# Hybrid attention kernel: one shift per image from a shared key sample, stacked heads in the second attention, and a partial sum joined on GpSimd

**Profile.** One profiled execution on the slowest core, in us unless ns is written; L12 is line 12 of the kernel. 1 busy time (PEld: TensorE's weight loads), 2 busy tenths in 40 slices (PEclk: granted clock), 3 DMA queues, 4 the chain that ended last, 5 costly groups with the idle time before them and its releaser, 6 DMA issues. The chain is left out here.

```text
span 2159.4 us, 87147 instructions
## 1 busy us (share of the span) xinstructions
PE 1926.6 (89%) x34968; PEld 1104.9 (51%) x34968; DVE 1493.2 (69%) x1332; ACT 1543.5 (71%) x2243; POOL 1525.4 (71%) x818
## 2 busy tenths in 40 slices
PE   8499999999999999999999999989999999999666
PEld 4255555555555555555555555555555555555343
DVE  5467767676768677676767677767767676768654
ACT  6377777777777777777777777777877777777330
POOL 0077877777888878787778788877877787878210
PEclk9799999999999999999999999999999999999678
DMA  9701111111110111111111110111111111110365
GB/s 263 234 14 35 53 35 53 35 53 35 42 35 32 35 36 53 35 53 35 53 35 42 35 46 22 46 42 35 53 35 53 35 53 36 42 33 33 132 254 177
DMA packets 51121, 132.77 MB, mean 61 GB/s; under 512 B 10827, under 2 KB 11723, under 8 KB 49931
## 3 DMA queue, kind: packets, MB, share of 16 engines
q1 hardware_dynamic: 50459, 125.86, 19.0%
q10 hardware_dynamic: 240, 0.88, 0.1%
HBM read 77.89 MB, written 38.63 MB: 54 GB/s over the span
## 5 line engine op out<-in xcount | busy, mean ns | idle before, releaser
L619 POOL TENSOR_TENSOR sampled_acc_g<-sampled_acc_g,sampled_probs_g 128x768 f32<-128x768 f32 x672 | 1259.5, 1874 | 205.9 <-ACT sampled_probs_g L574 171.0
L768 DVE TENSOR_REDUCE sampled_acc_v<-sampled_probs_v 128x768 f32<-128x2304 f32 x288 | 809.0, 2809 | 274.3 <-PE sampled_y_ps L466 264.7
L445 PE MATMUL sampled_s_ps<-sampled_q,sampled_k 97*32 97x384 f16 x13840 | 900.0, 335 | 78.4 <-ACT sampled_probs_g L574 60.8
L574 ACT ACTIVATE sampled_probs_g<-sampled_s_ps 128x768 f32<-128x768 f32 x864 | 701.3, 812 | 210.7 <-PE sampled_s_ps L445 182.0
L574 ACT ACTIVATE sampled_probs_v<-sampled_s_ps 128x768 f32<-128x768 f32 x864 | 699.5, 810 | 175.9 <-PE sampled_s_ps L445 144.8
L445 PEld LDWEIGHTS sampled_s_ps<-sampled_q,sampled_k 97*32 97x32 f16 x13840 | 320.0, 97 | 403.4 <-ACT sampled_probs_g L574 199.3
L522 PE MATMUL sampled_y_ps<-sampled_probs_g,sampled_v 128*32 128x192 f32 x6912 | 452.2, 335 | 0.0
L522 PE MATMUL sampled_y_ps<-sampled_probs_v,sampled_v 128*32 128x192 f32 x6912 | 451.8, 336 | 0.0
L619 POOL TENSOR_TENSOR sampled_acc_g<-sampled_probs_g 128x768 f32<-128x768 f32 x96 | 175.3, 1826 | 192.4 <-ACT sampled_probs_g L574 192.4
L522 PEld LDWEIGHTS sampled_y_ps<-sampled_probs_g,sampled_v 128*32 128x32 f32 x6912 | 199.2, 112 | 123.6 <-issue 56.8
L522 PEld LDWEIGHTS sampled_y_ps<-sampled_probs_v,sampled_v 128*32 128x32 f32 x6912 | 199.0, 112 | 102.4 <-issue 29.8
(11 more groups left out here) (157 smaller groups left out, 1436.3 us busy)
## 6 DMA issues: line engine op xcount, KB each, us to landing
t_all<-sampled_t_now SPq DMA_DIRECT2D x17, 576.0 KB, 3.3
sampled_q<-qk_hi SPq DMA_DIRECT2D x66, 144.0 KB, 2.7
sampled_k<-qk_hi SPq DMA_DIRECT2D x66, 144.0 KB, 3.2
sampled_v<-v_scr SPq DMA_DIRECT2D x33, 288.0 KB, 3.8
x_in<-in_x SPq DMA_DIRECT2D x32, 288.0 KB, 4.5
sampled_feat<-in_x SPq DMA_DIRECT2D x32, 288.0 KB, 4.3
x_tok_scr<-sampled_x_tok SPq DMA_DIRECT2D x16, 576.0 KB, 4.9
out<-sampled_f_later SPq DMA_DIRECT2D x32, 288.0 KB, 4.3
```

The lines of the kernel that those rows point to most:

```text
L445: last = nc.tensor.matmul(s_ps[t % 2][g * CI:(g + 1) * CI, b, 0:HALF], k[j][:, kt * P + g * CI:kt * P + (g + 1) * CI], q[j][:, cols], star ...
L574: nc.scalar.activation(probs_of(t).rearrange("p (b i) -> p b i", b=2), s_ps[t % 2][:, :, 0:HALF], ACT.Exp).then_inc(exp_done, 1)
L619: nc.gpsimd.tensor_tensor(acc[:, :], first, probs_of(t), ALU.add).then_inc(add_g, 2 if kt == 3 else 1)
L768: nc.vector.tensor_reduce(acc_v[done % BATCHES][:, :], probs_v[:, low:low + BATCH, :].rearrange("p r i -> p i r"), AX.X, ALU.add).then_inc ...
```

**Timings so far.**

- time, median of 3 runs: 2165.85 us (2163.38 to 2167.11)
- profiled execution, its own time: 2161.14 us
- its span: 2159.4 us
- TensorE (PE) busy: 1926.6 us, 89% of the span
- TensorE weight loads (PEld): 1104.9 us, 51%
- VectorE (DVE): 1493.2 us, 69%
- ScalarE (ACT): 1543.5 us, 71%
- GpSimd (POOL): 1525.4 us, 71%
- mean granted TensorE clock: 0.954
- TensorE idle ahead of the transposes of x_tok (line 407): 41.2 us, ended by VectorE's normalised x_tok
- TensorE idle ahead of the transposes of t_now (line 401): 16.8 us, mostly ended by VectorE's t_now

**Computes.**

```python
q, k, v = proj(features, Wq, bq), proj(features, Wk, bk), proj(features, Wv, bv)   # [16, 2304, 32]
kb = jnp.concatenate([k[:1], k[:-1]]); vb = jnp.concatenate([v[:1], v[:-1]])       # image before
ka = jnp.concatenate([k[1:], k[-1:]]); va = jnp.concatenate([v[1:], v[-1:]])       # image after

def attend(kk, vv):
    f = jnp.einsum('nqd,nkd->nqk', q, kk)
    a = jax.nn.softmax(f, axis=-1)
    y = jnp.einsum('nqk,nkd->nqd', a, vv)
    return z(y)                                    # Wz, bz
x = attend(kb, vb) + attend(ka, va) + features
t = tokens(x)
# linear attention: sum over 8 heads of Q (K^T V), on layer-normed tokens
t = t + L1_attn(ln(t))
t = t + L1_ffn(ln(t))                              # softmax over tokens, top 8 per expert, experts
```

**Patch.**

- One shift per image, for both neighbours: the sample is 32 keys of each neighbour, in a tile of its own (k_sample). Three score units of 6 products of 64 columns and one row unit per image replace two times five units (4, 4, 4, 4 and 2 products of 128 columns) and two row units. The same row is stored to both q tiles.
- The heads of the linear attention are stacked by halves on the 128 partitions: the gram_v unit is two products of 256 columns on two halves of the output partitions instead of one of 512, and the mix is 4 products over 128 rows instead of 8 over 64.
- GpSimd adds VectorE's third part to its own at tile 1 of the next query block (join_last), and the ones products join three parts instead of four, at tile 6 instead of tile 4; the output projection moves from tile 11 to 13. VectorE's first part gets a second buffer, so that its sum no longer waits for the denominators.
- VectorE also keeps the largest reciprocal of a denominator (one more maximum per query block), and the exact attention is done again when a denominator is too small as well.
- The stage-3 units move by some tiles.

```diff
 COLS = HW // 2
-DEN_AT, PROJECT_AT = 4, 11
+DEN_AT, PROJECT_AT = 6, 13
 CHUNK = 384
-SAMPLE = P
+SAMPLE = 64
 DEN_LIMIT = 1e30
+DEN_LOWEST = 1e-6
...
-def attend(nc, a, t_all, sample, worst=None):
+def attend(nc, a, t_all, sample, worst=None, worst_inverse=None):
...
         probs_v = sb("probs_v", [P, 2 * BATCH, SB])
-        acc_v = [sb(f"acc_v{b}", [P, SB]) for b in range(BATCHES)]
+        acc_v = [sb(f"acc_v{b}", [P, SB]) for b in range(BATCHES + 1)]
...
         shift = [sb(f"shift{j}", [P, KT], F16) for j in range(2)]
-        rows = [sb(f"rows{j}", [KT, P], F16) for j in range(2)]
+        rows = [sb(f"rows{j}", [KT, P], F16) for j in range(1 if sample else 2)]
+        k_sample = sb("k_sample", [3 * CI, sample or 1], F16)
...
         LCH = COLS // 4
+        HALF_HEADS = HEADS // 2 * C
...
         w_v2 = sb("w_v2", [P, HEADS * C])
-        qk_t = sb("qk_t", [C, HEADS, 2 * C])
+        qk_t = sb("qk_t", [P, HEADS // 2, 2 * C])
...
         gram = sb("gram", [P, C])
-        gram_v = sb("gram_v", [C, HEADS * C])
+        gram_v = sb("gram_v", [P, HEADS // 2 * C])
...
         s_ready, exp_done, pv_done = sem("s_ready"), sem("exp_done"), sem("pv_done")
-        sum_v, add_g, den_done = sem("sum_v"), sem("add_g"), sem("den_done")
+        sum_v, add_g, joined, den_done = sem("sum_v"), sem("add_g"), sem("joined"), sem("den_done")
...
         z_ready, t_written, t_saved, worst_done = sem("z_ready"), sem("t_written"), sem("t_saved"), sem("worst_done")
-        shift_set, rows_cast = sem("shift_set"), sem("rows_cast")
+        worst_i_done = sem("worst_i_done")
+        shift_set, rows_cast, sample_in = sem("shift_set"), sem("rows_cast"), sem("sample_in")
...
         LOAD = 7 * 16
+        SAMPLE_LOAD = 6 * 16
...
+        def acc_of(sbi, part):
+            return acc_v[BATCHES if part == 0 and sbi % 2 else part]
...
         KEYS = sample or CHUNK
-        score_units = [("score", tuple((t, 0) for t in range(u, min(u + 4, KT)))) for u in range(0, KT, 4)] if sample else \
+        TILES = KT // 3
+        score_units = [("score", tuple((t, 0) for t in range(u, u + TILES))) for u in range(0, KT, TILES)] if sample else \
...
         UNITS = len(shift_units)
+        SHIFT_AT = (74, 80, 86, 92)
         plan = []
-        for j in range(2):
-            for u, (kind, what) in enumerate(shift_units):
-                plan.append((j * PAIR_TILES + 9 + 32 * u // UNITS, kind, (1 - j, u, what), "v"))
-        IN_AT, SUM_AT, CENTRE_AT, SQUARE_AT = (15, 63), (20, 68), (22, 70), (27, 76)
-        VAR_AT, RSTD_AT, NORM_AT, BACK_AT = (34, 83), (39, 88), (42, 93), (46, 98)
+        if sample:
+            plan += [(SHIFT_AT[u], kind, (0, u, what), "v") for u, (kind, what) in enumerate(shift_units)]
+        else:
+            for j in range(2):
+                for u, (kind, what) in enumerate(shift_units):
+                    plan.append((j * PAIR_TILES + 9 + 32 * u // UNITS, kind, (1 - j, u, what), "v"))
+        IN_AT, SUM_AT, CENTRE_AT, SQUARE_AT = (17, 65), (24, 72), (26, 74), (28, 78)
+        VAR_AT, RSTD_AT, NORM_AT, BACK_AT = (34, 84), (38, 89), (42, 94), (49, 98)
...
             plan += [(BACK_AT[r] + 2 * i, "back", (r, i), "a") for i in range(NT // 3)]
-        plan += [(46, "gram", (), "v"), (49, "gram_v", (), "a"), (52, "mix", (), "v")]
-        plan += [(57 + 2 * c, "mixed", (c,), "v") for c in range(NCH)]
+        plan += [(48, "gram", (), "v"), (51, "gram_v", (), "a"), (55, "mix", (), "v")]
+        plan += [(58 + 2 * c, "mixed", (c,), "v") for c in range(NCH)]
...
+            def load_sample(first, second):
+                for g, ki in enumerate((first, second)):
+                    keys = slice(g * (sample // 2), (g + 1) * (sample // 2))
+                    for r, part in enumerate(("qk_hi", "qk_lo", "qk_hi")):
+                        sp.dma_start(k_sample[r * CI:(r + 1) * CI, keys],
+                                     a[part][ki, 0, CI:2 * CI, 0:sample // 2]).then_inc(sample_in, 16)
...
-                sp.wait_ge(rows_cast, casts)
-                sp.dma_start(q[j][3 * CI:3 * CI + 1, :].rearrange("o (t i) -> o t i", i=P), rows[j][:, :]).then_inc(row_in[j], 16)
+                if casts is not None:
+                    sp.wait_ge(rows_cast, casts)
+                sp.dma_start(q[j][3 * CI:3 * CI + 1, :].rearrange("o (t i) -> o t i", i=P),
+                             rows[0 if sample else j][:, :]).then_inc(row_in[j], 16)
...
+                if sample:
+                    store_row(1, None)
                 load_feat(n)
-                store_row(1, n * 2 + 2)
+                if not sample:
+                    store_row(1, n * 2 + 2)
...
                 load_pair(0, next_image, image)
+                if sample:
+                    load_sample(image, next_image if after is None else after)
...
                 sp.dma_start(t_all[:, image, :], t_now[:, :]).then_inc(t_saved, 16)
-                store_row(0, n * 2 + 3)
+                store_row(0, n + 2 if sample else n * 2 + 3)
...
+            if sample:
+                load_sample(0, 1)
...
                     last = nc.tensor.matmul(bank[:, i * KEYS:(i + 1) * KEYS], q[j][0:3 * CI, t * P:(t + 1) * P],
-                                            k[j][0:3 * CI, c * KEYS:(c + 1) * KEYS], start=True, stop=True)
+                                            k_sample[:, :] if sample else k[j][0:3 * CI, c * KEYS:(c + 1) * KEYS],
+                                            start=True, stop=True)
...
                 pe.wait_ge(read_v, n * L_V + (UNITS + upto("gram")))
-                last = nc.tensor.matmul(bank[0:C, :], gram[:, :], w_v2[:, :], start=True, stop=True)
+                for g in range(2):
+                    last = nc.tensor.matmul(bank[g * C:(g + 1) * C, 0:HALF_HEADS], gram[:, :],
+                                            w_v2[:, g * HALF_HEADS:(g + 1) * HALF_HEADS],
+                                            start=True, stop=True, skip_group_check=True)
...
                 pe.wait_ge(read_a, n * L_A + upto_a("gram_v"))
-                for h in range(HEADS):
+                for h in range(HEADS // 2):
                     last = nc.tensor.matmul(bank[:, 0:C], qk_t[:, h, :], gram_v[:, h * C:(h + 1) * C],
-                                            start=h == 0, stop=h == HEADS - 1)
+                                            start=h == 0, stop=h == HEADS // 2 - 1)
...
             m = (sbi - 1) % SBS
-            return m // NSB, m % NSB, y_ps[m % 2], acc_v + [acc_g[m % 2]]
+            return m // NSB, m % NSB, y_ps[m % 2], [acc_of(m, 0), acc_of(m, 1), acc_g[m % 2]]
...
             _, _, bank, acc = before(sbi)
-            pe.wait_ge(sum_v, n * SUM_V + (BATCHES * sbi + 2))
-            pe.wait_ge(add_g, n * ADD_G + (SUMS * sbi + RING // 2))
+            pe.wait_ge(joined, n * SBS + (sbi + 1))
...
                     last = nc.tensor.matmul(bank[g * CI:(g + 1) * CI, QG:2 * QG], ones[:, :], part[:, g * QG:(g + 1) * QG],
-                                            start=i == 0, stop=i == BATCHES, skip_group_check=True)
+                                            start=i == 0, stop=i == BATCHES - 1, skip_group_check=True)
...
             for h in range(HEADS):
-                last = nc.tensor.matmul(y_ps[0][0:C, h * C:(h + 1) * C], w_k[:, h, :], w_q[:, h, :], start=True, stop=True)
+                g, at = divmod(h, HEADS // 2)
+                last = nc.tensor.matmul(y_ps[0][g * C:(g + 1) * C, at * C:(at + 1) * C], w_k[:, h, :], w_q[:, h, :],
+                                        start=True, stop=True, skip_group_check=True)
...
             for g in range(4):
-                nc.tensor.matmul(y_ps[1][g * CI:(g + 1) * CI, 0:QG], ones[:, :], acc_g[1][:, g * QG:(g + 1) * QG],
-                                 start=True, stop=True, skip_group_check=True)
+                last = nc.tensor.matmul(y_ps[1][g * CI:(g + 1) * CI, 0:QG], ones[:, :], acc_g[1][:, g * QG:(g + 1) * QG],
+                                        start=True, stop=True, skip_group_check=True)
+            last.then_inc(den_done, 1)
             pe.wait_ge(loaded[0], LOAD)
+            if sample:
+                pe.wait_ge(sample_in, SAMPLE_LOAD)
...
                         pe.wait_ge(row_in[1 - j], n * 16 + (j + 2) * 16)
+                        if sample and j == 0:
+                            pe.wait_ge(loaded[1], (n + 1) * LOAD)
...
                                 pe.wait_ge(loaded[1 - j], (n + 1 + j) * LOAD)
+                                if sample:
+                                    pe.wait_ge(sample_in, n * SAMPLE_LOAD + 2 * SAMPLE_LOAD)
                             if unit[1] == "row" and unit[2][1] == len(score_units):
-                                pe.wait_ge(shift_set, n * 2 + (j + 2))
+                                pe.wait_ge(shift_set, n + 2 if sample else n * 2 + (j + 2))
...
             else:
-                out, src, func, args = gram_v[:, :], bank[0:C, :], ACT.Copy, {}
```

(34 more changed lines are left out.)

**Outcome.** New time over old: 0.9683, so faster.

The changed kernel took 2097.74 us (median of 4 runs, 2094.25 to 2099.58) beside 2166.48 us for the kernel before: a ratio of 0.9683 (0.9666 to 0.9700), or 69 us less. The forecast was 2062 us, 104 us less, with a range that ended at 2095 us.

What follows compares the result with a forecast made beforehand. TensorE was taken to bound the main loop. Products removed (97 us), row unit and tile breaks (about 5) and transposes (12) gave 114 us off, with 10 us of waits added: 2166 - 114 + 10 = 2062 us, range 2035 to 2095.

Steps and rivals of the forecast that it cites:

- TensorE bounds the loop, so products removed should leave the time: Main loop: TensorE is busy 464.6 of 500 us, so four cuts in its products (37, 36, 16, 8) save 97 us.
- Most of TensorE's idle time is short waits for an exponential, 78.4 us in all ahead of the scores: Steady stretch: most of what TensorE's busy time leaves is short waits for an exponential, 78.4 us in all ahead of scores.
- Three parts instead of four give 37 us for 10 us of waits: Ones products: dropping one of VectorE's three parts saves 37 us; 10 us allowed for TensorE's waits at tile 6.
- GpSimd fall behind where the centring of tokens adds its 2 us: GpSimd, at about 94%, falls behind at the centring; TensorE sometimes waits at tile 6, 10 us allowed.
- The later places of the transposes recover 12 of 58 us: TensorE's transposes: their later places should recover some 12 of the 58 us it stood ahead of them.
- VectorE loses more work than it gains: VectorE: loses more work (shift maxima) than it gains; no size given.
- A late join would be the way to a slower kernel: Join behind VectorE's last sum holds TensorE some 2 us in each of 97 blocks: about 2246 us; slower had chance 0.05.

**Why the direction was right and the size wrong.**

The change made the kernel 69 us faster (2166 to 2098 us), where 104 us were forecast. **The main cause is the second buffer of VectorE's first partial sum: put alone on the kernel before it gave 2089 us beside 2162 us, 74 us less.** The forecast's sum had no term for it beyond 12 us, which it put down to the later places of some units, so the right direction is in good part luck. All the rest, 82 us less work of TensorE, came out at about nothing: with the old places of the stage-3 units it still gives 33 us beyond the buffer, and the new places of those units give 39 us back. (Stage-3 units are the layer norm, the linear attention and the logits of the image before, done at fixed tile numbers of the loop; the change moved most of them by one to four tiles.)

How the buffer acts is seen in the timelines. Before, VectorE could not write its first sum until the ones products had read the last one. It stood there for 265 us in all, and with the buffer alone not at all; its queue is in order, so the normalised tokens behind that sum came late, and TensorE stopped for 2.6 us in each of 16 images ahead of their transposes (41.2 us), and 16.8 us more ahead of the transposes of the attention's output. With the buffer alone TensorE's idle time fell by 57.7 us and its busy time by 15.3 us, of which 7.6 us are the same scores and value products done in less time (1364.9 to 1357.3 us, overlaps counted once). No run took the buffer out of the changed kernel, so what it is worth there is not shown.

Point by point:

- **TensorE bounds the loop, so products removed should leave the time.** This step failed. By the groups' busy times the amounts were right: for a third of VectorE's share of the ones products, the smaller key sample, the mix over heads and the product with the value weights 95 us were measured and 97 forecast. But these groups overlap with their neighbours, and the time in which TensorE did nothing but them fell by only 78 us. Nor do they leave the time one for one. Adding all the rest of the change to the kernel with the buffer, at the old places, took 82 us off TensorE's busy time and put 52 us on its idle time: 29 ahead of the scores, for exponentials, 21 ahead of the transposes of the attention's output, 11 for the join, less 11 that had been left ahead of the transposes of the normalised tokens. In the kernel before TensorE was busy for 93% of a steady stretch and fed by ScalarE at 77% and GpSimd at 80%; with 4% of its work taken away the short waits for exponentials grew from 23 to 51 us (long stops of over 2 us left out).
- **Most of TensorE's idle time is short waits for an exponential, 78.4 us in all ahead of the scores.** Misread: 44 us of them were 16 long stops, one per image where a pass of the loop ends or begins, and 35 us short waits. The other 16 long stops, ahead of the transposes of the normalised tokens, were the time to be had.
- **Three parts instead of four give 37 us for 10 us of waits.** The three-part products save 30 us. The join (GpSimd adding VectorE's third part, so that three parts are left) gives nothing net: on the kernel before, buffer and join took 0.9653 of the time and the buffer alone 0.9656. In the changed kernel it costs 16 us: without it the kernel takes 0.9608 of the time before, with it 0.9683. With the squares three tiles later it gains 12 us (0.9619 with it, 0.9673 without). The forecast did see GpSimd fall behind where the centring of tokens adds its 2 us, but looked for the price at the ones products. The terms missed are not the wait there (21 us) but GpSimd's lateness at the centring of tokens, and what that does to the clock.
- **The later places of the transposes recover 12 of 58 us.** The step failed in both halves. 51 us of those waits went, but by the buffer: alone, with no unit moved, it removed 47 us of the 58, and with the join all. The new places do shorten one wait, that ahead of the transposes of the attention's output (7.4 us, and 21.0 with the old places), but on the whole they are a loss: they left two tiles between the centring on GpSimd and ScalarE's squares, where there had been five. ScalarE stood 50.8 us for GpSimd there, TensorE stopped for 3.2 us once per image, and so the stop that the buffer had removed was back under another name (32 stops of over 2 us before, 32 after, 16 with the buffer alone).
- **The granted clock had no term in the sum.** The deficit of the clock, which is the sum of 10 us times (1 - granted clock) over the windows from 130 to 1920 us, rose from 37 to 65 us. The same scores and value products kept TensorE busy for 1376.5 us after and 1364.9 before, overlaps counted once. It is the stops, not the density: without the join, on as dense a stream, they took 1346.8 us with 16 stops of over 2 us and a deficit of 28 us; with the squares moved three tiles the deficit fell to 31 us and TensorE's busy time by 20 us, while the products stayed the same. Their number alone does not tell it, as there were 32 before too. Those averaged 2.65 us and eight of them left the clock at its higher level (2.4 GHz); the 32 after averaged 2.95 us and none past 130 us did. From there to the end of the loop the array stood at its lower level (1.2 GHz) for 79 us before and 130 us after. The Trainium skill, in "TensorE: Matmul & The Clock Gate", section "What's actually happening", says that a monitor sets the array's clock by how busy it has lately been. The trace agrees: after the 3.2 us stop the granted clock was 0.70 for 10 us.
- **VectorE loses more work than it gains.** Wrong: its busy time rose from 1493 to 1547 us. The maxima fell from 104 to 28 us, but the new maximum of the reciprocals took 95 us and an addition of two blocks of y went from 34 to 77 us.
- **A late join would be the way to a slower kernel.** It did not come to that: the join waited 20.9 us in all for VectorE's sum, and TensorE 21.3 us for the join, where 2 us in each of 97 blocks would have been 194.

Moving the squares alone by three tiles removed the long stop and the clock's loss but gained only 14 us: later tokens made the gram product wait for 25.6 us. It takes the whole old set of places to gain 39.

What stays open is why the short waits for exponentials grow when the stream gets shorter (in the changed kernel they are 20 us, as its long stops stand in their place). GpSimd's load is not needed for it: they were 23 us with the buffer alone and 26 us with the join added to it, but 65 and 50 us in the two kernels without the join, where GpSimd is busy for 1528 us as in the kernel before. ScalarE's load was the same in all, 1529 to 1544 us, and no run lightened it. Nor did any run take out VectorE's new maximum of the reciprocals (95 us of work), which may be part of the 21 us ahead of the transposes of the attention's output: VectorE ended those waits. The shared key sample and the stacked heads were never run by themselves.

**What to carry to other kernels.**

Before costing a change by what it removes from the busy engine, look for what it does to in-order queues beside it: a buffer that lets one VectorE sum start without waiting was worth more here than 82 us less of matrix products. When work is moved onto an engine that stands at 80%, look at what else waits for that engine (here a centring two tiles ahead of ScalarE's squares), because its lateness stops the engine that feeds TensorE. And count TensorE's long stops: a stop can cost the slow stretch behind it as well as itself.

**What the hardware showed that was not expected.**

In these kernels a short VectorE addition or maximum with both inputs in SBUF did not end before the GpSimd instruction that was running when it started; one with an input in PSUM did. In the changed kernel, VectorE's groups:

```profile
L794 DVE TENSOR_TENSOR worst_inverse<-worst_inverse,sampled_recip 128x192 f32<-128x192 f32 x97 | 94.9, 979 | 3.3
L802 DVE TENSOR_TENSOR sampled_y_sum<-sampled_y_sum,sampled_y_one 128x192 f32<-128x192 f32 x49 | 77.2, 1576 | 1.7
...
L789 DVE TENSOR_TENSOR worst<-worst,sampled_y_ps 128x192 f32<-128x192 f32 x97 | 34.0, 350 | 36.5 <-PE sampled_y_ps L502 36.1
```

One addition of y after, and one before, each with the GpSimd additions (1.8 to 1.9 us each, three in a row) beside it:

```profile
1105.01 5.64 POOL L675 TENSOR_TENSOR sampled_acc_g<-sampled_acc_g,sampled_probs_g 128x768 f32<-128x768 f32 x3
1105.45 1.60 DVE L802 TENSOR_TENSOR sampled_y_sum<-sampled_y_sum,sampled_y_one 128x192 f32<-128x192 f32 x1
...
1024.63 5.64 POOL L619 TENSOR_TENSOR sampled_acc_g<-sampled_acc_g,sampled_probs_g 128x768 f32<-128x768 f32 x3
1026.14 0.53 DVE L740 TENSOR_TENSOR sampled_y_sum<-sampled_y_sum,sampled_y_one 128x192 f32<-128x192 f32 x1
```

After, the addition starts early in one of GpSimd's and takes 1.60 us; before, it starts near the end of one and takes 0.53. In the changed kernel 128 of the 146 such instructions of this shape ended 0.21 to 0.23 us after the GpSimd instruction beside them, and the other 18 took 0.36 us, with GpSimd idle or less than 0.14 us from its end. The maximum with an operand in PSUM took 0.36 us at most in all 97 cases. So the price depends on where in GpSimd's instruction VectorE starts, not on how busy GpSimd is: the addition of y took 689 ns on average in the kernel before, with GpSimd at 71% of the span, 785 ns with buffer and join added to that kernel, at 81%, and 1576 and 1579 ns in the changed kernel with the join and without it, at 81% and 74%. The Trainium skill, in "SBUF — State Buffer", section "SBUF: two separate sides", says that VectorE with two SBUF inputs and GpSimd lock a pair of ports for a whole instruction and the other waits. The trace agrees, with a wait of up to one GpSimd addition (1.85 us) ahead of a short instruction.
